# Spreading SyncE's transfers of a step by two waits and a split loop, in a graph layer on one Trainium2 core

## The chip, the cores and the metric

The kernel runs on one core of a Trainium2 chip, in one launch. The metric is the device time of that core in microseconds, from the start of an execution to its end. Five engines work side by side and meet through semaphores: TensorE (PE, with its weight loads as PEld), VectorE (DVE), ScalarE (ACT), GpSimd (POOL) and SyncE (SP). SyncE computes nothing here: it issues the plain DMAs, in the order of its program, and waits where its program says so. GpSimd issues the indirect DMAs (gathers). The transfers of both are carried by 16 DMA engines.

## The reference, cut to what matters

One layer of a graph network over 6,250 nodes of 128 features and 100,000 edges, which come sorted by their target node.

```python
hs, hd = h[src], h[dst]
e = concatenate([hs, hd], axis=1)
a1 = exp(relu(e @ W_att_1 + b_att_1))          # a2 and a3 alike: three heads
att1 = segment_sum(a1, dst, num_segments=N)
avg_a = (a1 / att1[dst] + a2 / att2[dst] + a3 / att3[dst]) / 3.0
m = avg_a * relu(relu(relu(hs @ W_msg_1 + b_msg_1) @ W_msg_2 + b_msg_2) @ W_msg_3 + b_msg_3)
h_neigh = segment_sum(m, dst, num_segments=N) / maximum(deg, 1.0)
out = relu(concatenate([h, h_neigh], axis=1) @ W_c1 + b_c1) @ W_c2 + b_c2
return layernorm(x + out)
```

A message depends on the source node alone, so it can be computed once per node. The weight of an edge depends on its source and its target.

## The kernel before, in words

**Start.** Messages of all nodes are computed in chunks and stored to a table in DRAM, each row 128 message values and the three logits of the node as a source. The logits of nodes as targets ("queries") go to a second DRAM table, and a third holds, for each edge, its target's place in a window of 48 nodes (`near_table`).

**Groups and units.** The sorted edges are cut into 391 groups of 256, each two tiles of 128. The 94 groups whose targets have the most edges ("hot": 384 nodes) are not gathered: for them counts of edges between each hot node and each source node are built by one-hot matmuls, and then, for each of 49 blocks of 128 source nodes, dense products of weights and messages are added up. The other groups are taken in 126 units: unit 0 has two groups, units 1 to 23 have four, units 24 to 125 have two. So that the gathers of the long units are fewer, the last two groups of nine of them (units 3, 5, ..., 19) have their messages computed ahead from "early rows", loaded by SyncE in nine blocks.

**A step.** The loop over steps is one per unit. What happens to a unit, in order of the engines:

- GpSimd gathers its message rows (L1224), one indirect DMA for each tile of 128 edges: four for a unit of two groups, eight for one of four, four where half of it is early. A unit of four groups takes two places of a ring of eight (`RING`), and ahead of a unit GpSimd waits on `s_sum` until the row sums of the unit that held the place are done.
- SyncE broadcasts the unit's places in the window to 48 partitions (`load_near`, L1240), 48 KB for two groups and 96 KB for four, and loads its queries (`load_q`, L1252), one small DMA of 48 rows for each group.
- VectorE turns the broadcast into a one-hot (L1769) one step or more ahead of the products; TensorE multiplies it with the queries (`edge_q`, L1357 and L1361, counted in `s_q`, one per unit), two units ahead of the row sums: `edge_q(i + 2)` stands in step i.
- VectorE adds source logits and selects (L1811, L1817), ScalarE takes exponentials, VectorE makes weights (L1837, L1842), TensorE makes the weighted sums and the row sums (`add_edges`, L1405 and L1411, counted in `s_sum`, one per group), VectorE adds them up (L1859).

In steps 0 to 23 TensorE and VectorE also count the hot edges (L1428; L1708, L1695), and in even steps TensorE transposes a block of early rows (`turn_early`, L1372), behind the counting products and ahead of the query products of that step. In steps 26 to 77 a dense block is worked on in each step (`hot_edges`, L1445, counted in `s_hm`). From step 80 on, chunks of the final layer are interleaved, three or four steps apart, eight steps of work each. The order on every engine is its program's order; no planner changes it.

**SyncE's loop.** For each step SyncE's program issues, in this order: in even steps from 2 to 16 the next block of early rows (`load_early`, L1273, 256 KB; it waits for the products of the block before, `s_e3`); the broadcast of every unit whose place in a ring of six comes free (`load_near`, waits on `s_q`); the queries of the unit six steps on (`load_q`, waits on `s_q`, with their row numbers in registers that are loaded 16 at a time, L1203); in steps 13 to 15 stores of 4-byte elements (L1305) and in step 22 a load that depends on them (L1310); from step 24 on a dense block of 64 KB (`load_block`, L1263, waits on `s_hm`); then loads and stores of final chunks. A wait holds up whatever stands behind it on SyncE.

The functions that the change touches follow. `taken(i, ring)` is the last unit that held the place of a ring that unit i needs, `groups_to(i)` the number of groups up to and with unit i, and `pair` is 2.

Of the kernel before, what the change touches and what calls it, by code (L numbers as in the profile page):

```python
# [57 lines left out]
AHEAD = 3  # L58
NEAR = 6
Q_RING = 5  # L60
# [32 lines left out]
def gnn_program(nc, x, x_t, src, dst, w_first, w_rest, b_rows, table, hot_table, near_table, q_table, early_table, out,  # L93
# [13 lines left out]
    pair = CHUNK // TILES  # L107
# [45 lines left out]
    with ctx:  # L153
# [128 lines left out]
        h1, at = area(0, 2, COLS)  # L282
        h2, at = area(at, 2, COLS)
        rows, at = area(at, THREE, CHUNK, ROW)
        T_RING = 5
        x_ring, at = area(at, T_RING, COLS)
        part_rest, at = area(at, n_blocks, HEADS)
# [318 lines left out]
        gath, at = area(0, RING * CHUNK, ROW)  # L606
# [455 lines left out]
        def edge_pass(first):  # L1062
# [6 lines left out]
            def taken(i, ring):  # L1069

                return sum(at < place[i] + places[i] - ring for at in place) - 1
# [5 lines left out]
            def groups_to(i):  # L1077

                return sum(len(u) for u in order[:i + 1])
# [129 lines left out]
            with Straight(nc) if first else nc.Block() as block:  # L1209
# [22 lines left out]
                def _(sp):  # L1232

                    def load_near(i):

                        n = len(order[i]) * GROUP
                        if taken(i, NEAR) >= 0:
                            sp.wait_ge(s_q, taken(i, NEAR) + 1)
                        at = order[i][0] * GROUP
                        sp.dma_start(near_of(i), near_table[at:at + n].partition_broadcast(WIN)).then_inc(  # L1240
                            s_near[place[i] % NEAR], 16)

                    window = window_registers(sp)

                    def load_q(i):

                        if i >= Q_RING:
                            sp.wait_ge(s_q, i - Q_RING + 1)
                        for j, g in enumerate(order[i]):
                            node = window(g)  # L1250
                            row = (node % P) * (n_blocks + 1) + node // P
                            sp.dma_start(q_eye[:, slot(i, j), 0:PARTS],  # L1252
                                         q_table[bass.ds(row, WIN, step=n_blocks + 1), :]).then_inc(s_qw[i % Q_RING], 16)

                    def load_block(b):
                        if b >= BLOCKS:
                            sp.wait_ge(s_hm, b - BLOCKS + 1)
                        m = block_nodes(b)
                        if b == 0:
                            sp.wait_ge(s_ones, 1)  # L1260
                            for j in range(THREE):
                                sp.wait_ge(s_tab[j], 16 * len(range(j, n_chunks, THREE)))
                        sp.dma_start(hot_block[0:m, b % BLOCKS, 1:1 + ROW],  # L1263
                                     table[b * P:b * P + m, :]).then_inc(s_hb[b % BLOCKS], 16)
# [20 lines left out]
                    if first:  # L1285
                        sp.wait_ge(s_qt, 32)
                    for i in range(Q_RING - 2):
                        load_q(i)
                    if first:
                        load_early(0)  # L1290
                    HOT_STORES = HOT_AT // 2
# [1 line left out]
                    for at in range(-AHEAD, n_steps):  # L1293
                        if first and at > 0 and at % EARLY_EVERY == 0 and at // EARLY_EVERY < EARLY:
                            load_early(at // EARLY_EVERY)
                        while loaded < n_units and taken(loaded, NEAR) <= at + 1:
                            load_near(loaded)
                            loaded += 1
                        if at + AHEAD + Q_RING - 2 < n_units:
                            load_q(at + AHEAD + Q_RING - 2)  # L1300
                        if first and HOT_STORES <= at < HOT_STORES + HEADS:
                            k = at - HOT_STORES
                            for h in range(HOT):
                                to = (k * HOT + h) * P
                                sp.dma_start(column(hot_table[to:to + P]), per_node[:, h, k:k + 1]).then_inc(s_hl, 16)  # L1305
                        if first and at == HOT_AT - 4:
                            sp.wait_ge(s_hl, 16 * HEADS * HOT)
                            sp.wait_ge(s_left, len(LEFT_STEPS) + 2)
                            sp.wait_ge(s_e2, EARLY)
                            sp.dma_start(hot_ld[:, :, :].rearrange("p k d -> p (k d)"),  # L1310
                                         hot_table[:].partition_broadcast(P)).then_inc(s_hl, 16)
                        if first and 0 <= at - HOT_AT + 2 < n_blocks:
                            load_block(at - HOT_AT + 2)
                        if first and at == hot_end:
                            sp.wait_ge(s_hm, n_blocks)
                            for c in range(2):
                                load(c)
                            load_late()
                        for c, step in final_steps(at):
                            if step == 5:  # L1320
                                load_behind(c)
                            if step == FINAL_STEPS - 1:
                                store(c)
# [691 lines left out]
```

## Time and profile before

| | |
|---|---|
| time, median of 3 runs | 986.15 us (982.23 to 986.34) |
| the profiled execution | 981.98 us |
| its span, first to last instruction | 978.2 us |
| mean granted TensorE clock, share of full speed | 0.791 |
| busy TensorE / its weight loads | 707.4 us (72%) / 576.5 us (59%) |
| busy VectorE | 598.1 us (61%) |
| busy ScalarE | 427.9 us (44%) |
| busy GpSimd | 571.9 us (58%) |

The busy times come from the page's first part; the issuing of plain DMAs by SyncE and register loads are not counted in it. Where a row names what ended an idle time, "remote" means that no instruction of this core is seen that released it, and "issue" that the engine waited for nothing that the profile shows. SPq is the queue of SyncE: its rows show when a DMA instruction was issued, not when it landed.

### The profile page before, as it was taken

To read this page: it belongs to the slowest core of one execution; us is meant where nothing else is said; L and a number is where in the kernel's file an instruction comes from. 1 tells how busy PE (TensorE), PEld (TensorE's weight loads), DVE (VectorE), ACT (ScalarE), POOL (GpSimd) and SP (SyncE) were. 2 spreads that over 40 slices of the span, in tenths; PEclk is the share of its full clock that TensorE was granted. 3 is DMA by queue.
4 is the path that set the end of the run, shared out by engine and by line. 5 is a ranking of instruction groups with operands and counts; after the bars stand their busy time and mean duration, and the time that the engine had idled before them with its cause. 6 is when DMAs were issued, how large, how long until landed. Compare 5 with 4: busy or idle time off the path is not lost.

```text
span 978.2 us, 17405 instructions
## 1 busy us (share of the span) xinstructions
PE 707.4 (72%) x5133; PEld 576.5 (59%) x5133; DVE 598.1 (61%) x1943; ACT 427.9 (44%) x1048; POOL 571.9 (58%) x605
## 2 busy tenths in 40 slices
PE   8952588888856744878777877777665766777685
PEld 4741376656634534777766766666554665666564
DVE  3762366586667753566666666665556766666776
ACT  4545265575543412555555555563012222222223
POOL 5657545564546666666666666666666666666610
PEclk9865577797767765887899789999778888887788
DMA  6762222222832222233332323232423433333311
GB/s 183 205 162 66 55 62 60 61 69 56 59 51 53 60 78 62 62 64 65 65 68 64 68 64 69 65 67 57 112 51 88 103 90 85 93 86 89 92 33 33
DMA packets 82742, 75.15 MB, mean 77 GB/s; under 512 B 34872, under 2 KB 66400, under 8 KB 82640
## 3 DMA queue, kind: packets, MB, share of 16 engines
q0 software_dynamic: 19008, 39.82, 20.4%
q1 hardware_dynamic: 63344, 34.00, 12.9%
q8 instruction: 44, 0.72, 0.3%
q14 instruction: 58, 0.48, 0.2%
q10 hardware_dynamic: 288, 0.13, 0.1%
HBM read 64.62 MB, written 9.26 MB: 76 GB/s over the span
## 4 chain that ended last, share of the span: by engine, by line
DVE 30%; PE 22%; issue 22%; another core or an unknown queue 15%; ACT 4%; SPq 3%; DVEq 2%; DMA 1%; ACTq 0%
DVE fin L1738 5%; PE bank L1405 4%; DVE acc L1859 4%; DVE work L1837 3%; DVE side L1769 2%; DVE counts L1708 2%; PE bank L1428 2%; PE bank L881 2%; PE bank L599 2%; DVE work L1811 2%; SPq L1252 2%; DVE fin L972 2%; DVE fin L1695 2%; PE bank L1357 2%
## 5 line engine op out<-in xcount | busy, mean ns | idle before, releaser
L1224 POOL DMA_INDIRECT work<-message_table,src_t x558 | 530.6, 951 | 340.7 <-issue 136.3
L1405 PE MATMUL bank<-work 128*128 128x144 f32 (+8 forms) x1188 | 212.2, 331 | 90.8 <-issue 60.7
L1405 PEld LDWEIGHTS bank<-work 128*128 128x128 f32 x1188 | 193.5, 238 | 107.9 <-issue 107.0
L1579 ACT COPY work<-bank 128x192 f32<-128x192 f32 (+7 forms) x126 | 37.7, 299 | 321.6 <-DVE work L1811 251.9
L1445 PE MATMUL bank<-work,fin 128*128 128x129 f32 (+1 forms) x882 | 132.6, 312 | 2.9 <-issue 2.7
L1811 DVE TENSOR_REDUCE work<-bank 128x12 f32<-128x36 f32 (+1 forms) x126 | 25.2, 200 | 170.9 <-remote 111.1
L1445 PEld LDWEIGHTS bank<-work,fin 128*128 128x128 f32 (+1 forms) x882 | 122.3, 222 | 6.3 <-issue 4.3
L1859 DVE TENSOR_TENSOR acc<-acc,bank 128x192 f32 (+8 forms) x297 | 88.8, 299 | 30.6 <-issue 7.6
L1518 ACT ACTIVATE bank<-hot_logit 128x384 f32<-128x384 f32 (+1 forms) x147 | 72.7, 494 | 78.5 <-DVE fin L1738 59.5
L881 PE MATMUL bank<-rest_w,acc 128*128 128x128 f32 x294 | 56.3, 363 | 61.5 <-DVE fin L972 38.8
L1738 DVE SCALAR_TENSOR_TENSOR fin<-bank,counts 128x384 f32<-128x384 f32 (+1 forms) x147 | 81.5, 554 | 21.4 <-issue 11.8
L1842 DVE TENSOR_TENSOR work<-bank,work 128x576 f32<-128x576 f32 (+7 forms) x126 | 86.2, 684 | 13.4 <-DVE work L1837 0.5
L1509 ACT ACTIVATE hot_logit<-logits_or_x,work 128x384 f32<-128x384 f32 (+1 forms) x147 | 88.2, 600 | 0.8
L881 PEld LDWEIGHTS bank<-rest_w,acc 128*128 128x128 f32 x294 | 50.2, 263 | 64.1 <-DVE fin L972 40.0
L1428 PE MATMUL bank<-fin 128*128 128x294 bf16 (+2 forms) x188 | 55.5, 432 | 31.1 <-issue 24.9
L1411 PE MATMUL bank<-work 128*4 128x48 f32 (+8 forms) x1188 | 71.0, 210 | 8.4 <-issue 8.3
L1411 PEld LDWEIGHTS bank<-work 128*4 128x4 f32 x1188 | 49.3, 92 | 27.5 <-issue 16.1
L1769 DVE TENSOR_SCALAR side<-side,less_col 48x512 bf16<-48x512 bf16 x149 | 51.8, 360 | 21.2 <-DMA side<-near_nodes 21.2
L1708 DVE TENSOR_TENSOR counts<-counts,bank 128x294 f32 (+2 forms) x94 | 56.4, 600 | 8.3 <-issue 7.7
L1357 PE MATMUL bank<-side 48*128 48x57 bf16 (+8 forms) x594 | 43.9, 190 | 23.6 <-issue 22.3
L1553 ACT ACTIVATE fin<-fin 128x128 bf16<-128x128 f16 x188 | 59.3, 387 | 0.0
L1837 DVE TENSOR_SCALAR work<-work 128x12 f32<-128x12 f32 (+1 forms) x126 | 36.3, 288 | 35.9 <-ACT work L1539 14.5
(150 smaller groups left out, 846.1 us busy)
## 6 DMA issues: line engine op xcount, KB each, us to landing
work<-message_table,src_t POOLq DMA_INDIRECT x558
side<-near_nodes SPq DMA_DIRECT2D x102, 48.0 KB
side<-logit_parts SPq DMA_DIRECT2D x297, 0.8 KB
message_table<-work SPq DMA_DIRECT2D x12, 262.0 KB
work<-message_table SPq DMA_DIRECT2D x48, 65.5 KB
work<-in_x_t SPq DMA_DIRECT2D x12, 256.0 KB, 3.2
fin<-in_x SPq DMA_DIRECT2D x11, 256.0 KB
logits_or_x<-in_x_t SPq DMA_DIRECT2D x11, 256.0 KB
```

The lines of the kernel that those rows point to most:

```text
L881: last = pe.matmul(to[:, k * P:(k + 1) * P], acc[:, k, nodes], wc1[:, 1, :], start=True, stop=True)
L1224: pool.indirect_dma_start(out=rows_of(n)[:, t, :], out_offset=None, in_=table[:, :], in_offset=bass.IndirectOffsetOnAxis(ap=src_t[:, h, g: ...
L1405: pe.matmul(sums[:, at:at + HEADS * w], rows_here[:, t, 0:P], wt_of(i)[:, t, :], start=h == 0, stop=h == TILES - 1)
L1411: last = pe.matmul(sums[SUMS_AT:SUMS_AT + HEADS + 1, at + HEADS * w:at + HEADS * w + w], a_col[:, i % THREE, t, :], mask_of(i)[:, t, :], s ...
L1428: pe.matmul(bank[COUNT_BANKS[g % FOUR]][:, 0:n], hot_lo[:, t % HOT_RING, :], hot_comb[:, t % HOT_RING, 0:n], start=h == 0, stop=h == TILES ...
L1445: last = pe.matmul(bank[SIDE_BANKS[h]][:, k * (P + 1):(k + 1) * (P + 1)], hot_wt[0:m, b % THREE, k, h * P:(h + 1) * P], rows_here, start=F ...
L1509: act.activation(hot_logit[0:m, n % TWO, :], hot_ld[0:m, k, :], ACT.Relu, bias=hot_block[0:m, b % BLOCKS, 1 + P + k:2 + P + k]).then_inc(s ...
L1518: act.activation(bank[EXP_BANK][0:m, 0:hot_nodes], hot_logit[0:m, n % TWO, :], ACT.Exp).then_inc(s_he, 1)
L1708: dve.tensor_tensor(here, here, bank[COUNT_BANKS[g % FOUR]][:, 0:w * n_blocks].rearrange("p (b d) -> p b d", d=w), ALU.add).then_inc(s_cad ...
L1738: dve.scalar_tensor_tensor(hot_wt[0:m, b % THREE, k, :], bank[EXP_BANK][0:m, 0:hot_nodes], FLT_MAX, counts[0:m, b, :], ALU.min, ALU.mult). ...
L1842: dve.tensor_tensor(wt_of(i).rearrange("p t (k w) -> p t k w", w=w), from_q(i)[:, :, PARTS:PARTS + w].unsqueeze(2).to_broadcast([P, n, HEA ...
L1859: dve.tensor_tensor(here, here, sums[:, at:at + (HEADS + 1) * w].rearrange("p (k w) -> p k w", w=w), ALU.add).then_inc(s_acc, 1)
```

## The change

SyncE's program of a step is given two further waits, and the query loads are cut in two. For steps from 0 on, the broadcast also waits until the row sums of the units up to and with this step are counted (`s_sum`, `groups_to(at)`). The queries also wait until the query products of this step (unit at + 2) are counted (`s_q`, `at + 3`). Then only the first group's query is loaded; those of the remaining groups (one or three) are loaded behind the 4-byte stores, the load that depends on them, and the dense block. The steps ahead of 0 have no new wait, but have the same split. The transfers themselves, their number, size and contents are as before.

```diff
--- before.py
+++ after.py
@@ -1242,11 +1242,11 @@
 
                     window = window_registers(sp)
 
-                    def load_q(i):
+                    def load_q(i, some):
 
                         if i >= Q_RING:
                             sp.wait_ge(s_q, i - Q_RING + 1)
-                        for j, g in enumerate(order[i]):
+                        for j, g in list(enumerate(order[i]))[some]:
                             node = window(g)
                             row = (node % P) * (n_blocks + 1) + node // P
                             sp.dma_start(q_eye[:, slot(i, j), 0:PARTS],
@@ -1285,7 +1285,7 @@
                     if first:
                         sp.wait_ge(s_qt, 32)
                     for i in range(Q_RING - 2):
-                        load_q(i)
+                        load_q(i, slice(None))
                     if first:
                         load_early(0)
                     HOT_STORES = HOT_AT // 2
@@ -1294,10 +1294,15 @@
                         if first and at > 0 and at % EARLY_EVERY == 0 and at // EARLY_EVERY < EARLY:
                             load_early(at // EARLY_EVERY)
                         while loaded < n_units and taken(loaded, NEAR) <= at + 1:
+                            if at >= 0:
+                                sp.wait_ge(s_sum, groups_to(at))
                             load_near(loaded)
                             loaded += 1
-                        if at + AHEAD + Q_RING - 2 < n_units:
-                            load_q(at + AHEAD + Q_RING - 2)
+                        coming = at + AHEAD + Q_RING - 2
+                        if coming < n_units:
+                            if at >= 0:
+                                sp.wait_ge(s_q, at + 3)
+                            load_q(coming, slice(0, pair // 2))
                         if first and HOT_STORES <= at < HOT_STORES + HEADS:
                             k = at - HOT_STORES
                             for h in range(HOT):
@@ -1311,6 +1316,8 @@
                                          hot_table[:].partition_broadcast(P)).then_inc(s_hl, 16)
                         if first and 0 <= at - HOT_AT + 2 < n_blocks:
                             load_block(at - HOT_AT + 2)
+                        if coming < n_units:
+                            load_q(coming, slice(pair // 2, None))
                         if first and at == hot_end:
                             sp.wait_ge(s_hm, n_blocks)
                             for c in range(2):
```

## Rows read from the trace of the kernel before

**Rows 1.** The page's groups: line, engine, operation, out<-in, xcount | busy, mean ns | idle before

```profile
L1224 POOL DMA_INDIRECT work<-message_table,src_t x558 | 530.6, 951 | 340.7 <-issue 136.3
```

**Rows 2.** The waits, whole span: engine, tile, line <- ended by: us, times, longest

```profile
POOL work L1224 <- issue: 136.3, 446, 0.4
POOL work L1224 <- remote: 130.3, 87, 4.3
...
POOL work L1224 <- PE bank L1411: 69.5, 24, 10.6
```

**Rows 3.** Work by stage: stretch, us, PE PEld DVE ACT POOL busy, clock, DMA, GB/s

```profile
415.00:692.00 277.00, 212.34 (x1746) 189.49 (x1747) 167.94 (x458) 155.49 (x353) 174.23 (x185) 0.88 0.30 67
728.00:923.00 195.00, 138.55 (x1097) 120.50 (x1096) 130.88 (x462) 50.14 (x164) 122.16 (x128) 0.84 0.36 90
```

**Rows 4.** GpSimd's timeline, dense stage: start, us, instruction, [idle before <-releaser]

```profile
415.22 0.95 POOL L1224 DMA_INDIRECT work<-message_table,src_t  x1 [1.35 <-remote]
...
691.84 0.95 POOL L1224 DMA_INDIRECT work<-message_table,src_t  x1 [1.32 <-remote]
```

**Rows 5.** GpSimd's timeline, final stage

```profile
838.85 0.95 POOL L1224 DMA_INDIRECT work<-message_table,src_t  x1 [1.20 <-remote]
...
923.02 0.94 POOL L1224 DMA_INDIRECT work<-message_table,src_t  x1 [1.29 <-remote]
```

**Rows 6.** GpSimd's timeline, behind eight and behind twelve gathers

```profile
350.44 0.94 POOL L1224 DMA_INDIRECT work<-message_table,src_t  x1 [2.06 <-remote]
...
362.10 0.95 POOL L1224 DMA_INDIRECT work<-message_table,src_t  x1 [1.96 <-remote]
...
379.48 0.95 POOL L1224 DMA_INDIRECT work<-message_table,src_t  x1 [2.67 <-remote]
```

**Rows 7.** GpSimd's timeline, one pair of units of four groups

```profile
140.02 0.94 POOL L1224 DMA_INDIRECT work<-message_table,src_t  x1 [2.22 <-remote]
...
148.90 0.95 POOL L1224 DMA_INDIRECT work<-message_table,src_t  x1 [4.18 <-PE bank L1411]
...
160.80 0.95 POOL L1224 DMA_INDIRECT work<-message_table,src_t  x1 [2.08 <-remote]
```

**Rows 8.** SyncE's queue in time, one dense step

```profile
524.88 0.35 SPq L1263 DMA_DIRECT2D work<-message_table  x1
525.28 0.43 SPq L1240 DMA_DIRECT2D side<-near_nodes  x1
526.07 1.01 SPq L1252 DMA_DIRECT2D side<-logit_parts  x2
```

**Rows 9.** SyncE's queue in time, one pair of units of four groups

```profile
130.87 0.31 SPq L1240 DMA_DIRECT2D side<-near_nodes  x1
132.56 6.84 SPq L1252 DMA_DIRECT2D side<-logit_parts  x4
144.74 0.35 SPq L1273 DMA_DIRECT2D hot_logit<-early_rows  x1
...
145.92 2.37 SPq L1252 DMA_DIRECT2D side<-logit_parts  x4
```

**Rows 10.** VectorE's and TensorE's timeline in the same pair

```profile
142.83 0.23 DVE L1811 TENSOR_REDUCE work<-bank 128x24 f32<-128x72 f32 x1 [5.29 <-PE bank L1361]
...
148.10 0.60 DVE L1769 TENSOR_SCALAR side<-side,less_col 48x512 bf16<-48x512 bf16 x2
...
150.45 0.60 PE L1372 MATMUL bank<-ident,hot_logit 128*128 128x128 f32 x4
...
154.51 0.56 PE L1411 MATMUL bank<-work 128*4 128x20 f32 x16
```

**Rows 11.** The chain of waits: start, us, piece

```profile
108.71 2.16 DMA side<-near_nodes
...
248.46 8.10 DMA hot_logit<-early_rows
```

**Rows 12.** The page's DMA issues: operation xcount, KB each, us to landing

```profile
work<-in_x_t SPq DMA_DIRECT2D x12, 256.0 KB, 3.2
```

## The prediction

> **What bounds the kernel now.** Read the page's groups first, then the waits, then the work by stage, then the gather's own timeline. The costliest group is GpSimd's gather of message rows: 558 instructions of 951 ns, 530.6 us busy in a span of 978.2, so no engine is full by its busy share [rows 1]. The waits split the idle time before these gathers: 446 of about 0.30 us that end in nothing the profile shows, 87 that end "remote", 130.3 us together, and only 24, 69.5 us, that end with TensorE's row sums [rows 2].
>
> The 87 are the point to understand. In the timeline they stand once per unit, ahead of its first gather, and their length goes with the number of gathers issued since the last one: 1.35 and 1.32 us behind four [rows 4], 1.96 behind eight, 2.67 behind twelve [rows 6]. A wait for another engine would not know that number. From one unit's first gather to the next unit's it is 6.01 us for four (415.22 to 691.84 are 46 units: 276.62 / 46 = 6.01) and 17.38 for twelve (362.10 to 379.48), so a further gather costs (17.38 - 6.01) / 8 = 1.42 us, not the 0.95 + 0.30 that the rows of single gathers show. Read so, GpSimd is still working off its gathers in these waits, and 558 x 1.42 = 792 us of the 978 are its own work. The pace does not depend on what else runs: the dense stage, with a block of 128 rows loaded in each step, 67 GB/s and 212 us of TensorE work in 277, goes at 6.01 per unit; the final stage, without the dense block, at 90 GB/s, goes at 84.17 / 14 = 6.01 (838.85 to 923.02, 14 units) [rows 3 to 5]. I take GpSimd as the bound from about 300 us to 923, except for a few steps.
>
> Earlier, in the units of four groups, a pair of units takes 20.8 us (140.02 to 160.80). Its odd half, 148.90 to 160.80, is a batch of eight gathers and again GpSimd's: TensorE's row sums of that step end at 154.51 + 0.56 = 155.07 by the records, 5.7 us before GpSimd goes on. Its even half, 140.02 to 148.90, is four gathers and then 4.18 us in which GpSimd does wait for TensorE [rows 7, 10]. So here something else than GpSimd can cost time, in 8.9 us of each pair.
>
> **The change part by part.** The sum is made against the profiled execution, 981.98 us (span 978.2 and 3.8 around it); the median of the three runs, 986.15, is 4.2 above it. The change removes no transfer and adds none. SyncE gets two more waits in a step, and the query loads are cut into two loops; the waits are on SyncE, which has nothing to do for most of a step (dense step: block at 524.88, broadcast 525.28, two queries until 527.08, then idle until the next block) [rows 8]. The instructions themselves I cost at 0.
>
> *Broadcast behind the row sums of its step.* In the units of four groups the row sums that now release the broadcast of unit i are those of unit i-4, which also release unit i's gathers; so its new time can be read from GpSimd: for unit 7, 140.02 in place of 130.87 [rows 7, 9]. VectorE turns it into a one-hot at 148.10 [rows 10]; that is 8.1 us, and the broadcast of 96 KB took 2.16 us in the chain [rows 11]. The lead left is 5.9 us, cost 0. In units of two groups it is issued at step s and used by VectorE in step s+4: over 18 us. If that cover were gone VectorE would wait for the difference in each step; nothing points there.
>
> *Query loads behind query products.* Unit s+6 is loaded after the products of unit s+2 and used by those of unit s+6, four steps: 24 us in the dense stage, 41 us before it. Cost 0.
>
> *Dense block between the halves.* It waits for the dense products of its own step before and after the change, and the row sums and query products now asked for come ahead of those on TensorE. Cost 0. The half behind it moves with it, and still has more than three steps.
>
> *What is queued behind the new waits.* First, in the final stage, loads and stores of final chunks come up to a step, 6 us, later. A chunk's load serves the chunk two further on, seven steps later, and its third step of work, five steps after the load: 30 us. Cost 0. No broadcast is left after step 118 of 125 and no query after 119, so the tail has no new wait; nor has the start, where the waits are left out for negative steps.
>
> Second, the early rows (256 KB, nine loads). Eight of them come behind the queries of an odd step. Those queries went out at 132.56 to 139.40, 6.84 us for four because SyncE was held up in the late part of a batch of eight; unhindered they take 2.37. Now they start when VectorE sees the products, 142.83, and end between 145.2 (after 2.37) and 149.7 (after 6.84); the early load, at 144.74 now, so goes out 0.5 to 5 us later, say 2.5 [rows 9, 10]. A load of 256 KB took 3.2 us in the start [rows 12], so it would land at 150.4, and TensorE turns those rows at 150.45. At the far end TensorE waits some 2.5 us. But this falls into the odd half of the pair, where TensorE was done 5.7 us before GpSimd. I take 0; the bounds are 0 and 8 x 2.5 = 20 us. The three steps with 4-byte stores, after which one early load took 8.10 us [rows 11], shift with it; I allow 5 us either way.
>
> *What goes.* In the odd halves SyncE's four queries no longer fall into the late part of the batch. A batch of eight took 11.90 us with them (148.90 to 160.80) and 11.66 without (350.44 to 362.10) [rows 6, 7]. Eight pairs at 0.24 are 1.9 us at the most, none at the least; since the even batch now gets the queries, I take 1. In the dense and final stage, two equal paces under two patterns of transfers leave nothing to win: 0.
>
> Sum: 981.98 - 1.0 = 981.0 against the profiled execution, 0.1% less; against the median 985.
>
> The Trainium skill, page "DMA: Bandwidth & Descriptors", section "Rules for kernel authors", speaks against the edit: a transfer should be issued early and waited for late. By that rule every delayed load would be a risk; the leads of 5.9 us and more above say that here it binds for the early rows alone, which makes the second rival below.
>
> **The rivals.** *(1) Transfers collide.* If the 1.3 us ahead of each unit were the landing of gathers held up by SyncE's transfers, spreading those would shorten it towards the 0.30 between gathers. In the dense stage alone that is 46 x 1.0 = 46 us, and the run would take about 940. For it: the wait is called "remote", and gathers and SyncE's transfers are in flight together. Against: the pace is 6.01 at 67 GB/s and at 90, and the wait grows with the gathers. A weaker form, in which only the held-up queries and TensorE beside them get free, gives 5 to 12 us, so 974 to 980.
> The skill's page of the same title, section "Issuing engines are not separate DMA queues", says that transfers of SyncE and GpSimd run on the same 16 engines and interleave, and this rival is what would follow if that set the pace; by the equal paces the trace does not agree that it does.
>
> *(2) The early rows come late (slower).* Place: the transposes of early rows at even steps up to 16. If the load comes more than about 2 us later than now, TensorE waits, and if the 5.7 us behind GpSimd are not there for it (the even half then starts late), 8 x 1 to 2.5 us are lost, 8 to 20, and with the stores up to 25: about 998. It decides from the point where landing passes the end of the counting products ahead of the transposes. For it: the forecast landing is within 0.1 us of the need. Against: the margin of the odd half.
>
> *(3) The waits do nothing.* If the new waits are met on arrival everywhere, the time is 986 +- 2. For it: both loads already wait for earlier query products, and in the dense step they go out together at one point, within 1.8 us [rows 8]. Against: in the early stage the broadcast must move by 9 us (130.87 to 140.02). This differs from the forecast in nothing that can be measured.
>
> **How the numbers follow.** This kernel's three runs lie 0.4% apart, so 0.5%, 4.9 us, is about what can be told from no change. Forecast with rival 3: 0.60, of which 0.56 stays within 0.5% and 0.02 falls on each side. Rival 1 strong 0.05, weak 0.16; rival 2 0.19. Of the weak form of 1 about 0.01 and of rival 2 about 0.01 stay within. So faster 0.22, same 0.58, slower 0.20. The likeliest case's own range is 981 to 990. To leave out no more than 0.2, the wide one takes in the weak form of rival 1 and half of rival 2: 974 to 998.
>
> **What would show it.** Right: 6.01 us per unit in the dense and final stage as before; 20 to 21 us per pair in the early stage, its odd half near 11.7; the four queries of an odd step in about 2.4 to 4.5 us; broadcasts at the instant of GpSimd's first gather; no wait of VectorE for near_nodes beyond the one at the start. Wrong to the fast side: waits ahead of a unit under 1.2 us, or a pair under 19.5. Wrong to the slow side: transposes of early rows that wait on their load, and pairs over 21.5.

## The result and the profile after

The changed kernel takes 993.18 us (median of 35 runs, 984.9 to 1002.41) where the kernel before, run as often beside it, takes 986.34 (975.45 to 999.18). The ratio is 1.0088, 95% interval 1.0063 to 1.0112: slower by 0.9%, some 8.7 us by the ratio and 6.8 by the medians. The ratio leaves out each kernel's runs that are over 1.5% above its fastest, which lifts the ratios in the table below, where the kernel before has more runs than the others and loses more of them, so the medians of all runs stand beside them there; the profiled execution of the changed kernel, at 1003.74 us, is itself longer than any of the 35.

The profiled execution of the changed kernel spans 999.7 us against 978.2. That is more than the loss, so a second trace of each kernel (e5, e8) stands below. The group of GpSimd's gathers looks as before [rows 1]. Of their waits the one for TensorE's row sums has grown most, from 69.5 to 77.7 us [rows 2], and TensorE waits longer for early rows. (The change shifts the line numbers behind it by seven: the transposes of early rows are now L1379, the third products L1397, the row sums L1418.)

```profile
L1224 POOL DMA_INDIRECT work<-message_table,src_t x558 | 532.2, 954 | 351.3 <-issue 135.9
```

The waits of the changed kernel (engine, tile, line <- ended by: us, times, longest):

```profile
POOL work L1224 <- PE bank L1418: 77.7, 21, 12.2
...
PE bank L1379 <- DMA hot_logit<-early_rows: 29.6, 4, 10.9
...
DVE side L1776 <- DMA side<-near_nodes: 22.6, 1, 22.6
```

and the same wait of TensorE in the kernel before:

```profile
PE bank L1372 <- DMA hot_logit<-early_rows: 9.3, 3, 4.4
```

TensorE waits 20 us longer for early rows (6.5 of it for the first block, in the start). The first gather of each unit tells where the time goes. GpSimd's timeline of the changed kernel, at its first unit, for an ordinary pair, for units 17, 18, 19 and 21, and for both ends of the dense and of the final stage:

```profile
76.65 0.95 POOL L1224 DMA_INDIRECT work<-message_table,src_t  x1 [2.72 <-DMA message_table<-work]
...
147.77 0.95 POOL L1224 DMA_INDIRECT work<-message_table,src_t  x1 [2.05 <-remote]
...
156.46 0.94 POOL L1224 DMA_INDIRECT work<-message_table,src_t  x1 [3.97 <-PE bank L1418]
...
168.40 0.94 POOL L1224 DMA_INDIRECT work<-message_table,src_t  x1 [2.14 <-remote]
...
250.54 1.08 POOL L1224 DMA_INDIRECT work<-message_table,src_t  x1 [2.20 <-remote]
...
259.48 1.01 POOL L1224 DMA_INDIRECT work<-message_table,src_t  x1 [4.10 <-PE bank L1418]
...
279.02 0.94 POOL L1224 DMA_INDIRECT work<-message_table,src_t  x1 [9.78 <-PE bank L1418]
...
309.96 0.95 POOL L1224 DMA_INDIRECT work<-message_table,src_t  x1 [12.21 <-PE bank L1418]
...
434.07 0.95 POOL L1224 DMA_INDIRECT work<-message_table,src_t  x1 [1.40 <-remote]
...
711.59 0.94 POOL L1224 DMA_INDIRECT work<-message_table,src_t  x1 [1.26 <-remote]
...
895.46 0.94 POOL L1224 DMA_INDIRECT work<-message_table,src_t  x1 [3.96 <-PE bank L1418]
...
943.48 0.94 POOL L1224 DMA_INDIRECT work<-message_table,src_t  x1 [1.30 <-remote]
```

The same four units in the kernel before:

```profile
244.00 0.95 POOL L1224 DMA_INDIRECT work<-message_table,src_t  x1 [2.16 <-remote]
...
252.76 0.95 POOL L1224 DMA_INDIRECT work<-message_table,src_t  x1 [3.99 <-PE bank L1411]
...
264.66 0.95 POOL L1224 DMA_INDIRECT work<-message_table,src_t  x1 [2.19 <-remote]
...
291.30 0.95 POOL L1224 DMA_INDIRECT work<-message_table,src_t  x1 [10.64 <-PE bank L1411]
```

The pair is unchanged: 20.63 us against 20.78 [rows 7]. So is the dense stage: 277.52 us for 46 units, 6.03 each, against 6.01 [rows 4]; and the final stage: 48.02 us for 8 units, 6.00 against 6.01 [rows 5]. (One gather of that stage waits longer, 3.96 us for TensorE; a wait like it stood seven units earlier in the kernel before, so units 85 to 123 take 231.9 us now and 231.2 before.) In the dense stage the transfers are indeed spread: the broadcast now leaves 3.7 us behind the dense block, where it left 0.4 us behind it [rows 8].

```profile
520.64 0.35 SPq L1263 DMA_DIRECT2D work<-message_table  x1
...
524.35 0.31 SPq L1240 DMA_DIRECT2D side<-near_nodes  x1
```

Between the first gathers of units 17 and 21 it is 59.42 us against 47.30: 12.1 us lost in four units, and unit 18 to 19 alone takes 19.54 against 11.90. A unit of four groups takes two of eight places, so unit 19's first gather waits for the row sums of step 15. Of the 21.5 us between the two spans, 6.2 lie ahead of the first unit's gathers and belong to neither kernel, as the run e8 below shows; the rest, 3.2, is spread.

What TensorE and SyncE do in steps 13 to 16 leads to the cause. SyncE's queue in the changed kernel, in steps 13 and 15 and up to the early loads behind them:

```profile
256.57 0.32 SPq L1252 DMA_DIRECT2D side<-logit_parts  x1
256.93 1.59 SPq L1310 DMA_DIRECT2D hot_logits<-per_node  x3
258.91 4.12 SPq L1252 DMA_DIRECT2D side<-logit_parts  x3
263.08 0.42 SPq L1273 DMA_DIRECT2D hot_logit<-early_rows  x1
...
288.23 0.32 SPq L1252 DMA_DIRECT2D side<-logit_parts  x1
288.60 1.37 SPq L1310 DMA_DIRECT2D hot_logits<-per_node  x3
290.33 1.73 SPq L1252 DMA_DIRECT2D side<-logit_parts  x3
292.09 0.43 SPq L1273 DMA_DIRECT2D hot_logit<-early_rows  x1
```

and TensorE's third products (which free the buffer of the early rows) and transposes (which need the next block):

```profile
255.84 1.14 PE L1397 MATMUL bank<-rest_w,hot_logit 128*128 128x128 f32 x8
...
270.83 1.11 PE L1379 MATMUL bank<-ident,hot_logit 128*128 128x128 f32 x4 [8.94 <-DMA hot_logit<-early_rows]
...
284.22 1.14 PE L1397 MATMUL bank<-rest_w,hot_logit 128*128 128x128 f32 x8
...
301.64 1.12 PE L1379 MATMUL bank<-ident,hot_logit 128*128 128x128 f32 x4 [8.24 <-DMA hot_logit<-early_rows]
```

In the kernel before the same two steps read, on SyncE's queue and on TensorE:

```profile
243.37 0.84 SPq L1305 DMA_DIRECT2D hot_logits<-per_node  x3
248.46 0.32 SPq L1273 DMA_DIRECT2D hot_logit<-early_rows  x1
...
269.69 0.32 SPq L1273 DMA_DIRECT2D hot_logit<-early_rows  x1
```

```profile
246.38 2.05 PE L1390 MATMUL bank<-rest_w,hot_logit 128*128 128x128 f32 x8
...
256.61 0.66 PE L1372 MATMUL bank<-ident,hot_logit 128*128 128x128 f32 x4 [1.06 <-DMA hot_logit<-early_rows]
...
267.25 1.14 PE L1390 MATMUL bank<-rest_w,hot_logit 128*128 128x128 f32 x8
...
277.77 1.12 PE L1372 MATMUL bank<-ident,hot_logit 128*128 128x128 f32 x4 [3.80 <-DMA hot_logit<-early_rows]
```

Before, stores and queries were out when the third products ended at 248.43, and the early load left at 248.46; it landed 8.1 us later [rows 11], and TensorE, ready at 255.55, waited 1.06. Now the first query waits for the query products of the step, stores and three queries stand behind it, and the early load leaves at 263.08, 6.1 us after the third products (256.98). It still takes 7.75 us to land, so TensorE waits 8.94. At step 16 it is 6.7 us (285.36 to 292.09) and 9.55 us, for a wait of 8.24; before, the load left 1.3 us late (268.39 to 269.69) and took 8.1, for a wait of 3.80.

### The profile page after: what moved, and what is told of

It is laid out like the page before. It is cut to its first block, busy times and chain, and to the rows that moved or that the text cites. A ratio compares the mean times of both kernels' runs of the same rounds, so it can differ in the third digit from the quotient of the medians.

```text
span 999.7 us, 17647 instructions
## 1 busy us (share of the span) xinstructions
PE 710.5 (71%) x5133; PEld 574.3 (57%) x5133; DVE 601.6 (60%) x1943; ACT 427.8 (43%) x1048; POOL 573.5 (57%) x605
## 3 DMA queue, kind: packets, MB, share of 16 engines
q0 software_dynamic: 19008, 39.82, 19.0%
## 4 chain that ended last, share of the span: by engine, by line
DVE 30%; issue 23%; PE 21%; another core or an unknown queue 14%; SPq 4%; ACT 3%; DMA 2%; DVEq 2%; ACTq 0%
DVE fin L1745 5%; DVE acc L1866 4%; PE bank L1412 4%; DVE work L1844 3%; DVE side L1776 3%; PE bank L881 3%; SPq L1252 3%; DVE counts L1715 3%; PE bank L1435 2%; DVE fin L972 2%; DVE work L1818 2%; DMA hot_logit<-early_rows 2%; DVE fin L1702 2%; PE bank L1364 1%
## 5 line engine op out<-in xcount | busy, mean ns | idle before, releaser
L1412 PE MATMUL bank<-work 128*128 128x144 f32 (+8 forms) x1188 | 206.4, 333 | 34.8 <-DVE acc L1866 28.0
L1452 PE MATMUL bank<-work,fin 128*128 128x129 f32 (+1 forms) x882 | 142.3, 305 | 63.0 <-issue 57.4
L1818 DVE TENSOR_REDUCE work<-bank 128x12 f32<-128x36 f32 (+1 forms) x126 | 25.3, 201 | 189.8 <-remote 119.9
L1418 PE MATMUL bank<-work 128*4 128x48 f32 (+8 forms) x1188 | 72.4, 211 | 12.6 <-issue 12.3
L1418 PEld LDWEIGHTS bank<-work 128*4 128x4 f32 x1188 | 50.0, 92 | 29.9 <-issue 19.1
L1776 DVE TENSOR_SCALAR side<-side,less_col 48x512 bf16<-48x512 bf16 x149 | 52.8, 367 | 22.6 <-DMA side<-near_nodes 22.6
L1715 DVE TENSOR_TENSOR counts<-counts,bank 128x294 f32 (+2 forms) x94 | 56.7, 603 | 8.4 <-issue 7.5
L1364 PE MATMUL bank<-side 48*128 48x57 bf16 (+8 forms) x594 | 44.1, 191 | 21.2 <-DMA side<-logit_parts 17.1
```

Of the source, the lines that this page charges most:

```text
L1412: pe.matmul(sums[:, at:at + HEADS * w], rows_here[:, t, 0:P], wt_of(i)[:, t, :], start=h == 0, stop=h == TILES - 1)
L1418: last = pe.matmul(sums[SUMS_AT:SUMS_AT + HEADS + 1, at + HEADS * w:at + HEADS * w + w], a_col[:, i % THREE, t, :], mask_of(i)[:, t, :], s ...
L1452: last = pe.matmul(bank[SIDE_BANKS[h]][:, k * (P + 1):(k + 1) * (P + 1)], hot_wt[0:m, b % THREE, k, h * P:(h + 1) * P], rows_here, start=F ...
L1715: dve.tensor_tensor(here, here, bank[COUNT_BANKS[g % FOUR]][:, 0:w * n_blocks].rearrange("p (b d) -> p b d", d=w), ALU.add).then_inc(s_cad ...
L1776: dve.tensor_scalar(here, here, less_col[0:WIN, 0:1], 0.0, ALU.add, ALU.is_equal).then_inc(s_eq, 1)
```

## The experiments

Theory A: the whole loss is this queue in steps 13 to 16. Each table row has the ratio to the kernel before on the same chip with its interval, both medians, and from GpSimd's timeline the time between the first gathers of units 17 and 22, which holds the loss, and of units 22 and 28.

| kernel | ratio (95%) | median / before | units 17-22 | 22-28 |
|---|---|---|---|---|
| before, first trace | | | 59.2 | 47.2 |
| changed, first trace | 1.0088 (1.0063, 1.0112) | 993.2 / 986.3 | 71.4 | 47.2 |
| e1 changed, stores late | 1.0037 (0.9991, 1.0084) | 996.3 / 998.6 | 51.6 | 56.7 |
| e2 before, stores late | 1.0020 (0.9973, 1.0066) | 993.7 / 998.6 | 53.1 | 48.3 |
| e3 changed, 13-16 as before | 1.0059 (1.0015, 1.0103) | 995.7 / 998.6 | 59.0 | 47.6 |
| e4 changed in 13-16 alone | 1.0107 (1.0016, 1.0199) | 1002.0 / 998.6 | 62.5 | 47.7 |
| e5 changed, again | 1.0102 (1.0049, 1.0155) | 1008.6 / 1000.1 | 64.8 | 47.7 |
| e6 row-sum wait alone | 1.0038 (1.0004, 1.0071) | 1001.3 / 1000.1 | 58.1 | 47.7 |
| e7 query wait and split | 1.0110 (1.0063, 1.0157) | 1007.2 / 1000.1 | 64.9 | 47.7 |
| e8 before, again | 1.0020 (0.9968, 1.0072) | 998.7 / 1000.1 | 55.6 | 47.6 |
| e9 before, stores at start | 1.0077 (1.0043, 1.0111) | 995.9 / 989.3 | 53.3 | 47.1 |
| e10 changed, early load first | 1.0019 (0.9978, 1.0060) | 987.3 / 989.3 | 57.6 | 47.1 |
| e12 changed, stores at start | 1.0013 (0.9970, 1.0055) | 986.6 / 989.3 | 53.2 | 47.2 |
| e13 before, stores late, again | 0.9976 (0.9941, 1.0012) | 985.7 / 989.3 | 53.9 | 49.8 |
| e14 split alone | 1.0061 (1.0019, 1.0103) | 999.8 / 1001.0 | 60.1 | 47.6 |
| e15 query wait, unsplit | 1.0207 (1.0158, 1.0256) | 1013.2 / 1001.0 | 68.4 | 47.7 |
| e16 changed, stores ahead | 1.0010 (0.9961, 1.0060) | 995.2 / 1001.0 | 56.4 | 47.6 |
| e17 half rows | 1.0022 (0.9966, 1.0078) | 1000.4 / 1001.0 | 60.2 | 47.5 |

The kernel before against itself (e8) gives 1.002, so a total within 0.5% of it says little, and the traces carry the verdicts. Units 17 to 22 fall into two sets, 2.3 us apart: the five traces in which an early load of steps 13 to 16 stands behind both the query wait and the stores of its step (changed, e4, e7, e15 and the changed kernel again, e5) show 62.5 to 71.4 us, all others 51.6 to 60.2. TensorE's granted clock in these units does not sort them: e7 takes 64.9 us at 0.81 of full speed, e10 and e14 take 57.6 and 60.1 at 0.70 and 0.64.

**Same kernels again (e5, e8).**

> The changed kernel as it is, beside the two halves of the change on the same chip. Both theories: ratio 1.005 to 1.010. Theory A (the loss falls in steps 13 to 16, where the early rows are queued behind the 4-byte stores and the queries that follow them): in the trace the units before step 13 keep the pace of before within 2 us in all, and units 18 to 22 lose 8 to 12 us. Rival B (loss spread over the run): no single place loses over 3 us.

> The kernel before as it is, for a second trace and for how far two sets of runs of one kernel differ. All theories: ratio 0.998 to 1.002; early-row waits of 0 to 4 us at steps 14 and 16. If the time ahead of the first unit's gathers (70.4 us in the first trace of before, 76.7 in that of the changed kernel) differs from 70.4 by some us, that part of the difference between the two traces belongs to neither kernel.

The loss is there again: 64.8 us against 55.6 in units 17 to 22, 9.2 us, at a ratio of 1.0102. From unit 0 to unit 17 it is 178.0 against 176.6, so no other place of the early stage loses over 3 us, against rival B. From unit 28 on e5 takes 5.2 us longer than e8, but e4, which is there as before, takes 4.6 longer than e3, which is changed there, so this is not read as the change's. The transposes of steps 14 and 16, in e5 and then in e8:

```profile
272.06 1.12 PE L1379 MATMUL bank<-ident,hot_logit 128*128 128x128 f32 x4 [3.56 <-DMA hot_logit<-early_rows]
...
299.13 1.12 PE L1379 MATMUL bank<-ident,hot_logit 128*128 128x128 f32 x4 [8.06 <-DMA hot_logit<-early_rows]
```

```profile
266.94 1.11 PE L1372 MATMUL bank<-ident,hot_logit 128*128 128x128 f32 x4 [5.02 <-DMA hot_logit<-early_rows]
...
287.40 0.66 PE L1372 MATMUL bank<-ident,hot_logit 128*128 128x128 f32 x4 [0.62 <-DMA hot_logit<-early_rows]
```

So the two waits vary from trace to trace: 8.94 and 8.24, then 3.56 and 8.06 us in the changed kernel; 1.06 and 3.80, then 5.02 and 0.62 in the one before, where I expected at most 4. Between e8 and e5 they grow by 6.0 us in all, of the 9.2 lost. The rest is not traced to an instruction; TensorE's granted clock, 0.71 in e5 and 0.85 in e8 over these units, may have a part in it. And the start is no property of a kernel. The first gather in e8, the kernel before, comes when the changed kernel's came (76.65 above), and 6.4 us later than the 70.43 of the first trace of before:

```profile
76.80 0.95 POOL L1224 DMA_INDIRECT work<-message_table,src_t  x1 [2.09 <-DMA message_table<-work]
```

**Place: with the change in some steps only (e3, e4).** The edits, shortened:

```diff
-                            if at >= 0:                 # both new waits, and the split
+                            if at >= 0 and at not in (13, 14, 15, 16):     # e3
+                            if at in (13, 14, 15, 16):                     # e4
```

> The changed kernel, but in steps 13 to 16 SyncE's program is as before: no new waits and no split. Theory A: the loss is gone, ratio 0.997 to 1.002. Rival B: four steps of 126 are no matter, ratio 1.006 to 1.010.

> The kernel before, with the new waits and the split in steps 13 to 16 alone. Theory A: the whole loss, ratio 1.007 to 1.010, with the waits of TensorE for early rows at some 8 us each. Rival B: ratio 0.999 to 1.002.

Without the change in these four steps units 17 to 22 take 59.0 us, as before, though the ratio, 1.0059, lies outside what Theory A expected while the median lies 0.3% below that of before: by the total undecided, by the trace as expected. With the change in these four alone they take 62.5 and TensorE waits 4.01 and 3.46 us, half of the 8 expected; the ratio 1.0107 has an interval from 1.0016, and the median is 0.3% above that of before. A part of the loss, not shown to be all of it.

**Which half (e6, e7).** e6 is the kernel before with `sp.wait_ge(s_sum, groups_to(at))` ahead of `load_near`; e7 is the changed kernel without that line.

> The kernel before with only the broadcast's wait for row sums, queries unsplit and without their new wait. Theory A: row sums of a step end ahead of its query products, so this wait lets SyncE go on early enough for stores, queries and the early load to be issued about when TensorE's third products free the buffer; ratio 0.999 to 1.003. Rival C (the broadcast's delay itself costs, as VectorE's one-hot then waits for it): ratio 1.005 to 1.010 and VectorE waits for near_nodes in many steps.

> The changed kernel without the broadcast's new wait: the queries' wait for query products and the split remain. Theory A: this wait is what puts the stores and the last three queries behind the products of the step and the early load behind both, so nearly the whole loss, ratio 1.004 to 1.010, with early-row waits of 6 to 9 us at steps 14 and 16. Rival C: ratio 0.998 to 1.002.

The query half has the loss: 1.011, with the waits of TensorE (e7):

```profile
266.33 1.11 PE L1377 MATMUL bank<-ident,hot_logit 128*128 128x128 f32 x4 [7.27 <-DMA hot_logit<-early_rows]
...
294.77 1.11 PE L1377 MATMUL bank<-ident,hot_logit 128*128 128x128 f32 x4 [8.17 <-DMA hot_logit<-early_rows]
```

The broadcast's wait alone leaves units 17 to 22 at 58.1; its 1.0038 lies between the two expected ranges and is not told apart from e8's 1.002. VectorE waits for near_nodes once, 21.5 us at the start, and not in many steps, so rival C falls.

**Wait or split (e14, e15).** e14 drops both waits and keeps the split; e15 keeps the query wait alone, without the broadcast's, and loads all queries behind it in one loop.

> The kernel before with the split of the query loads alone: first query ahead of the 4-byte stores, the rest behind them, no new wait. Theory A1 (the wait makes SyncE late; the order of stores and queries is no matter as long as both are out before the third products end): ratio 0.998 to 1.003, early rows waited for under 5 us at steps 14 and 16. Theory A2 (the split itself, three queries between stores and early load, is the cost): 1.004 to 1.010.

> The kernel before with the queries' new wait alone, all queries of a step together behind it and the stores behind them. Theory A1: the loss, ratio 1.005 to 1.011, early rows issued 3 us or more after the end of the third products in steps 13 and 15 and waited for 6 to 9 us. Theory A2: 0.998 to 1.003.

```profile
274.73 1.11 PE L1375 MATMUL bank<-ident,hot_logit 128*128 128x128 f32 x4 [6.37 <-DMA hot_logit<-early_rows]
...
304.32 1.11 PE L1375 MATMUL bank<-ident,hot_logit 128*128 128x128 f32 x4 [9.98 <-DMA hot_logit<-early_rows]
```

These are e15's transposes. The wait is the cost: 1013.2 against 999.8 for the split alone, on one chip. In e14 the transposes of steps 14 and 16 wait for no load, as Theory A1 has it; its ratio of 1.0061 is in the range of A2, but stands against a median 0.1% under that of before, and units 17 to 22 (60.1) are where the kernels without the wait are. That the unsplit wait has a ratio of 1.0207, more than the whole change, was expected by neither theory. In units 17 to 22 it takes 68.4 us, between the two traces of the changed kernel. Its early loads go out less late (3.35 and 4.23 us after the third products) and take longer to land (10.99 and 10.46 us); why is not settled.

**Order in SyncE's queue (e10, e16).** e10 issues the early load one step earlier, behind the first query and ahead of the stores; e16 puts the stores ahead of both waits.

```diff
-                        if first and at > 0 and at % EARLY_EVERY == 0 and at // EARLY_EVERY < EARLY:
-                            load_early(at // EARLY_EVERY)
...
                             load_q(coming, slice(0, pair // 2))
+                        to_come = at + 1                                   # e10
+                        if first and to_come > 0 and to_come % EARLY_EVERY == 0 and to_come // EARLY_EVERY < EARLY:
+                            load_early(to_come // EARLY_EVERY)
                         if first and HOT_STORES <= at < HOT_STORES + HEADS:
```

> The changed kernel with one thing moved: the load of early rows for an even step is issued in the odd step before it, behind the first query and ahead of the 4-byte stores and of the last three queries. Both new waits and the split stay. Theory A (it is the place in SyncE's queue that costs, behind stores and queries): early load issued within 1 us of the end of the third products, waits of TensorE for it at steps 14 and 16 under 3 us each, ratio 0.996 to 1.003. Rival D (the stores stretch the landing of the early rows wherever they stand in the step, so that order alone gives nothing back): the load takes 7 us and more as before, waits of 5 us and more, ratio 1.005 to 1.010.

> The changed kernel with the 4-byte stores of steps 13 to 15 issued first in their step, ahead of both new waits. Theory A1: by the time of the early load the stores are gone, it stands behind the queries alone as in the other steps, ratio 0.997 to 1.004 and waits for early rows under 4 us. Rival E (the early load behind the queries is late enough on its own where gathers are slowed by the stores): ratio 1.005 to 1.010.

Both give the loss back with both waits and the split in place: ratios 1.0019 and 1.0010, medians under those of before. e10's queue and transposes:

```profile
251.46 0.35 SPq L1273 DMA_DIRECT2D hot_logit<-early_rows  x1
252.15 1.30 SPq L1311 DMA_DIRECT2D hot_logits<-per_node  x3
```

```profile
259.74 0.66 PE L1380 MATMUL bank<-ident,hot_logit 128*128 128x128 f32 x4 [1.46 <-DMA hot_logit<-early_rows]
...
281.86 0.60 PE L1380 MATMUL bank<-ident,hot_logit 128*128 128x128 f32 x4
```

At step 14 rival D is half right: the load still needs 8.3 us (251.46 to 259.74) with the stores now behind it, but it leaves as soon as the third products end (251.42), and TensorE waits 1.46. At step 16 it is the other way round: the load leaves at 277.34, 5.9 us after the third products (271.48) and not within 1 us as expected, but is there before TensorE asks for it at 281.86, in 4.5 us at the most. So lateness and time to land both count, and the place in the queue acts on both. In e16 the loads leave 2.5 and 3.1 us late and land in 6.2 and 3.7, for waits of 3.65 and 1.84 us, under the 4 expected.

**The stores elsewhere (e1, e2, e13, e9, e12).** One number is changed, in the changed kernel (e1, e12) and in the one before (e2, e13, e9):

```diff
-                    HOT_STORES = HOT_AT // 2
+                    HOT_STORES = 17          # e1, e2, e13
+                    HOT_STORES = -AHEAD      # e9, e12
```

> The changed kernel, with the 4-byte stores moved from steps 13 to 15 to steps 17 to 19, behind the last load of early rows. Theory A (the loss is the early rows of steps 14 and 16, which TensorE waited 8.9 and 8.2 us for in the changed kernel against 1.1 and 3.8 before, because each goes out behind stores that now start some 10 us later): those two waits fall under 2 us each, and the kernel is no slower than the one before, ratio 0.990 to 1.000. Rival B (the new waits cost a little in every step, or in another stage): ratio stays at 1.006 to 1.010.

> The kernel before, with the same stores moved to steps 17 to 19 and nothing else. Theory A: its own smaller waits of 1.1 and 3.8 us for early rows go, ratio 0.992 to 0.998. Rival B: the stores are hidden in the kernel before, ratio 0.999 to 1.001.

> The kernel before with the 4-byte stores in steps 17 to 19, once more, beside the other places of the stores on one chip. Theory A: ratio 0.993 to 0.999; if it is at 0.999 to 1.002, the gain in units 13 to 22 is given back where the stores now stand.

> The kernel before with the 4-byte stores ahead of step 0 (steps -3 to -1), nothing else. Theory A: no wait for early rows over 1 us from step 6 on, 2 to 5 us less in units 13 to 22, ratio 0.994 to 0.999, unless the stores lengthen the first units by as much, which the start of unit 4 against unit 0 would show.

> The changed kernel with the 4-byte stores ahead of step 0, both waits and the split kept. Theory A: with no stores beside early rows the new waits cost nothing, so it equals the kernel before with the same stores at the start within 0.3%, and ratio 0.994 to 1.001. Rival B (the query wait itself costs, stores or not): ratio 1.005 to 1.010.

With the stores out of the way units 17 to 22 take 51.6 to 53.9 us in all five, changed or not, and the early loads of steps 14 and 16 land in 2.9 us in e1 (258.25 to 261.18, 277.36 to 280.31): there the query wait is free, against rival B. But the stores take their price along, and it is higher with the query wait. In e1 units 22 to 28, where the stores now act, take 56.7 us, 9.0 more than in e3 on the same chip, though no early load stands there; in the kernel before the same stores cost 0.7 us in e2 and 2.7 in e13 (against e3 and e10). In e1 VectorE's L1818 waits 15.2 us there for something that the profile does not name. So early rows are one way in which this wait and these stores cost time together, and not the only one. The ratios of e1 and e2, 1.0037 and 1.0020, lie above what Theory A expected, with intervals that hold 1. In e9 the stores stand ahead of the first broadcasts of the loop, and VectorE waits 36.49 us, to 136.06, for one that SyncE issued at 123.11, 13 us to land where a broadcast took 2.16 in the chain [rows 11]:

```profile
136.06 0.61 DVE L1769 TENSOR_SCALAR side<-side,less_col 48x512 bf16<-48x512 bf16 x2 [36.49 <-DMA side<-near_nodes]
```

The units up to 17 then take 185.7 us against 173.4 in e13 on the same chip, and the ratio is 1.0077, where I expected under 0.999: a miss. e12, the changed kernel, pays the same price by its trace (VectorE waits 35.9 us, the units up to 17 take 183.1), and yet its ratio is 1.0013. The two were expected within 0.3% of each other and are 0.6% apart; from unit 17 on their traces agree within 0.2 us, and why the totals differ stays open. Stores in steps 17 to 19 (e2, e13) look best, with medians 0.5% and 0.4% under those of before, but 1.0020 and 0.9976 with intervals that hold 1 don't make it a gain.

**What sets the pace of 6.0 us (e17).**

```diff
-                                    out=rows_of(n)[:, t, :], out_offset=None, in_=table[:, :],
+                                    out=rows_of(n)[:, t, 0:P // 2] if n >= LONG else rows_of(n)[:, t, :],
+                                    out_offset=None, in_=table[:, :],
```

> The kernel before, but from unit 24 on each gather brings only the first 64 of the 131 values of a row (the rest of the work goes on with what lies in the buffer). If GpSimd's own work on a gather sets the pace, as the prediction has it: still 5.9 to 6.1 us per unit in the dense and the final stage. If the transport of the rows sets it: 4.5 to 5.2 us per unit.

e17 leaves out half of every row from unit 24 on, so only its times count. GpSimd's timeline, 46 units apart, and the bytes of its queue:

```profile
421.53 0.94 POOL L1224 DMA_INDIRECT work<-message_table,src_t  x1 [1.47 <-remote]
...
702.65 0.94 POOL L1224 DMA_INDIRECT work<-message_table,src_t  x1 [1.37 <-remote]
```

```profile
q0 software_dynamic: 19008, 25.90, 16.0%
```

The kernel before moves 39.82 MB in that queue with as many packets. With a third of them gone the unit takes 281.12 / 46 = 6.11 us, and the same 46 units take 6.11 us each in e14 too, on the same chip with whole rows: the bytes don't set the pace. Whether GpSimd's own work does, or the number of packets, this run can't tell.

## Why the prediction was wrong

The forecast was no change; it is slower by 0.9%, inside the range of 974 to 998, on the side that was given 0.20. That the range holds it is in part luck: its upper end came from half of rival 2, eight losses of 1 to 2.5 us, and what happened is two larger ones.

**Right.** Spreading SyncE's transfers leaves the pace of the dense and final stage where it was: 6.03 and 6.00 us. Rival 1 falls with it, and e17 adds that the bytes of the rows don't set the pace. That GpSimd's own work sets it, as the prediction has it, fits these runs but is not shown. The broadcast's lead holds: VectorE waits for near_nodes once, at the beginning (22.6 us; 21.2 before). The ordinary pairs cost nothing: the early load leaves at 154.49, 2.2 us after the end of the third products at 152.26, where 2.5 was taken, and the pair keeps its 20.63 us.

**Missed, small.** The 1 us from odd halves is not there: the batch of eight takes 11.94 us (156.46 to 168.40) as before [rows 7].

**The step that failed** is the early rows in "what is queued behind the new waits", in its last sentence: the steps with 4-byte stores "shift with it; I allow 5 us either way". The mechanism was rival 2's, but its size was taken from the ordinary pairs (3.2 us to land, 2.5 us late, a margin of 5.7 us behind GpSimd) and spread over eight of them. The row that said otherwise was among the rows: 8.10 us for an early load behind stores [rows 11]. There the load has no reserve, because TensorE needs it 7.1 us after the third products (248.43 to 255.55) and it takes 8.1. So lateness goes to TensorE, and it is greater there, 6.1 and 6.7 us instead of 2.2, as three stores and three queries stand ahead in the queue. TensorE's wait is lateness and landing less the time for which it has other work: 0.0 + 8.1 - 7.1 and 1.3 + 8.1 - 5.6 us before, 6.1 + 7.75 - 4.9 and 6.7 + 9.55 - 8.0 in the changed kernel. Most of the growth is lateness. The 5.7 us of the odd half are too few for waits of 8.94 and 8.24: unit 19's gathers then wait 9.78 us for row sums. The two waits grew by 7.88 (8.94 - 1.06) and 4.44 us (8.24 - 3.80), 12.3 together, against 12.1 lost between units 17 and 21. That these two agree is a matter of these two traces; in e5 and e8 it was 6.0 of 9.2. The runs e7 and e15 show the query wait as the cause, e10 and e16 the place in the queue.

The Trainium skill, page "DMA: Bandwidth & Descriptors", section "Rules for kernel authors", says to issue a DMA early and wait for it late. The trace agrees, in the place where it had to be read: the two loads without slack went out 6.1 and 6.7 us late and were waited for 7.9 and 4.4 us longer, while the one of an ordinary pair, 2.2 us late, cost nothing.

## What to carry to other kernels

When a wait is put into the program of an engine that issues DMAs, go through everything that stands behind it in each step, and look first for steps that differ from the ordinary one: the dearest load is the one whose landing is already the last thing its consumer waits for. Its cost is then its lateness and its time to land, less what the consumer has to do in between, and here moving that one load ahead in the queue gave it back. Two single traces of one kernel can differ by several microseconds before the loop even starts, and by 4 us in one wait (1.06 and 5.02), so take a second trace of each and compare them stage by stage.

## What the runs showed of the hardware

- Transfers issued beside or behind three stores of 128 elements of 4 bytes, 0.5 KB each, mostly took longer: an early load of 256 KB 7.75 and 9.55 us in the changed kernel (2.9 in the same steps of e1, without the stores), a broadcast of 96 KB 13 us in e9 (2.16 [rows 11]). Not always: e10's load of step 16, issued ahead of them, took 4.5 at the most. Moved to another step, they cost there: 9.0 us in units 22 to 28 of e1 with the query wait, 0.7 and 2.7 in e2 and e13 without it.
- A gather with half the bytes is not cheaper in pace: 6.11 us for the four of a unit at 25.90 MB, and 6.11 at 39.82 in e14 on the same chip.
- The time to the first gather of the loop varied from 69 to 80 us over these traces, with the same program ahead of it.
